# Pool logits of a MetaFormer block: group buffers doubled, a group's scaling, turning and shifting moved beside the steps of the next group

**Profiler page.** One profiled execution on the slowest core, in us unless ns is written; L12 is line 12 of the kernel. 1 busy time (PEld: TensorE's weight loads), 2 busy tenths in 40 slices (PEclk: granted clock), 3 DMA queues, 4 the chain that ended last, 5 costly groups with the idle time before them and its releaser, 6 DMA issues. The chain is left out here.

```text
span 11072.2 us, 227055 instructions
## 1 busy us (share of the span) xinstructions
PE 9175.7 (83%) x74360; PEld 5707.1 (52%) x74361; DVE 7021.0 (63%) x9766; ACT 5868.7 (53%) x7888; POOL 2900.5 (26%) x1766
## 2 busy tenths in 40 slices
PE   9888879999994999999999957999999998427427
PEld 6777765555541555555555524555555554326426
DVE  0776648888882777777777736777777777242242
ACT  2222223333322877887777737888888887221221
POOL 0000013333331333333333313333333433000000
PEclk9556679999996999999999968999999999669769
DMA  4222225555556222222222233322233222314415
GB/s 122 72 80 86 84 84 150 155 154 156 155 151 162 75 75 78 75 79 79 75 77 77 74 95 95 81 81 78 78 80 82 78 78 76 74 40 132 128 44 164
DMA packets 1467415, 1068.27 MB, mean 96 GB/s; under 512 B 963318, under 2 KB 1159238, under 8 KB 1466202
## 3 DMA queue, kind: packets, MB, share of 16 engines
q1 hardware_dynamic: 1386972, 951.18, 31.5%
q10 hardware_dynamic: 79872, 109.11, 3.4%
HBM read 765.02 MB, written 227.71 MB: 90 GB/s over the span
## 5 line engine op out<-in xcount | busy, mean ns | idle before, releaser
L1601 DVE SCALAR_TENSOR_TENSOR sa_prod<-sa_group,sa_hat_y 120x1536 f32<-120x1536 f32 x1024 | 1795.6, 1754 | 1280.5 <-PE sa_group L1322 1276.2
L1525 POOL TENSOR_TENSOR sa_moved<-sa_moved,sa_hat_y 120x1536 f32<-120x1536 f32 x512 | 1767.2, 3451 | 2495.8 <-ACT sa_moved L1413 2495.8
L1322 PE MATMUL sa_group<-sa_hat_x,sm_sel 32*120 32x512 f32 x9216 | 1751.8, 643 | 99.7 <-issue 86.4
L1360 PEld LDWEIGHTS sa_result<-sa_prod,sa_table 120*64 120x64 f32 x24576 | 1334.5, 137 | 587.5 <-issue 391.7
L1360 PE MATMUL sa_result<-sa_prod,sa_table 120*64 120x128 f32 x24576 | 1554.6, 276 | 0.0
L1466 ACT ACTIVATE sa_far<-sa_xy,sa_node_x 96x512 f32<-96x512 f32 x1548 | 1022.6, 708 | 0.0
L1413 ACT ACTIVATE sa_moved<-sa_group 120x1536 f32<-120x1536 f32 x512 | 743.3, 1452 | 491.7 <-PE sa_group L1322 491.7
L1590 DVE SCALAR_TENSOR_TENSOR sa_hat_x<-sa_far,sa_slope 96x1024 f32<-96x1024 f32 x772 | 934.7, 1211 | 0.1
L282 PE MATMUL pr_ppr<-pr_wc,pr_xs 64*128 64x128 f32 x4096 | 781.0, 434 | 149.3 <-DVE pr_pre L337 144.7
L1471 ACT ACTIVATE sa_slope<-sa_far,sa_slow_end 96x1024 f32<-96x1024 f32 x774 | 889.9, 1150 | 25.3
L1315 PE MATMUL sa_group<-sm_z,sm_om_w 97*96 97x512 f32 x1548 | 780.0, 643 | 77.6 <-DMA sm_om_w<-low_om_scratch 77.6
(11 more groups left out here) (330 smaller groups left out, 13240.8 us busy)
## 6 DMA issues: line engine op xcount, KB each, us to landing
sa_table<-table_scratch SPq DMA_DIRECT2D x774, 360.0 KB
pr_xs<-in_x SPq DMA_DIRECT2D x512, 128.0 KB, 2.6
ge_xd<-ge_x1T SPq DMA_DIRECT2D x512, 128.0 KB, 2.6
table_scratch<-su_wide SPq DMA_DIRECT2D x72, 648.0 KB
sm_z<-xr_scratch SPq DMA_DIRECT2D x262, 128.0 KB
sa_xa<-xr_scratch SPq DMA_DIRECT2D x258, 128.0 KB, 3.0
sa_xa<-x_scratch SPq DMA_DIRECT2D x258, 128.0 KB, 3.0
st_xs<-in_x SPq DMA_DIRECT2D x256, 128.0 KB, 2.6
```

What stands on the lines that cost most here:

```text
L1322: last = nc.tensor.matmul(group[0:KROWS, g, third, :], sel[strip, :], src(strip), start=True, stop=True)
L1360: last = nc.tensor.matmul(result[C * half:C * half + C, u, 0, P * (k % 2):P * (k % 2) + P], table[:, u, third, 2 * k + j, :], tokens[:, k] ...
L1525: pool.tensor_tensor(moved[:, k], moved[:, k], hat_y[:, u], ALU.mult).then_inc(prod_pool, 1)
L1601: nc.vector.scalar_tensor_tensor(out=prod[:, k].rearrange("p t n -> p (t n)"), in0=group[0:KROWS, g].rearrange("p t n -> p (t n)"), scalar ...
```

**Starting point.**

| what | value |
|---|---|
| median of three executions | 11251.5 us (11084.72, 11251.5, 11252.3) |
| the profiled execution, its own time | 11074.06 us |
| span of the profile | 11072.2 us |
| PE, DVE, ACT, POOL busy over the span | 9175.7, 7021.0, 5868.7, 2900.5 us |
| the phase of the change, first image | 9539 to 9809 us and its last turning |
| the same phase, second image | 10336 to 10607 us |

**Reference program.**

```python
def _ln_t(v, eps=1e-05):
    m = jnp.mean(v, axis=-1, keepdims=True)
    s = jnp.var(v, axis=-1, keepdims=True)
    return (v - m) / jnp.sqrt(s + eps)
...
t = _to_tokens(x)                      # 2 images x 65536 tokens x 64 channels
t = t + _L1_ffn_ref(_ln_t(t), ...)
...
# in _L1_ffn_ref, 32 experts:
logits = jnp.einsum('bsd,ed->bse', x, gate_w) + gate_b
probs = jax.nn.softmax(logits, axis=1)
vals, idx = jax.lax.top_k(probs.transpose(0, 2, 1), K)
```

**Patch.**

`raw`, `logit`, `var` and `sd` have two halves, taken in turn by group. ScalarE takes the square root of a group and goes straight on to the next group's steps; VectorE takes the reciprocal after the next group's first copy; GpSimd scales one half while the other fills; TensorE transposes group g-1 after the third step of group g; ScalarE writes the turned logits between the squares of the third and fourth step of group g. The last group is turned after the loop. The same instructions run, in another order; semaphores start from preset counts.

```diff
--- before.py
+++ after.py
@@ -1973,8 +1973,8 @@
         eps = s.sb("eps", [P, 1])
         xs = s.sb("xs", [P, 2 * G, N])
         sq = s.sb("sq", [P, 2, BLK, C])
-        var, sd = s.sb("var", [P, G * BLK]), s.sb("sd", [P, G * BLK])
-        raw, logit = s.sb("raw", [P, G, BLK, POOLS]), s.sb("logit", [P, G, BLK, POOLS])
+        var, sd = s.sb("var", [P, 2, G * BLK]), s.sb("sd", [P, 2, G * BLK])
+        raw, logit = s.sb("raw", [P, 2, G, BLK, POOLS]), s.sb("logit", [P, 2, G, BLK, POOLS])
         pc = s.ps("pc", [P, 2, 2, N])
         pg = s.ps("pg", [P, N])
         pt = s.ps("pt", [P, 2, N])
@@ -2010,15 +2010,24 @@
             pool.memset(eps[:, :], 1e-5).then_inc(zeroed, 1)
             pool.memset(wcg[:, :, :], 0.0).then_inc(zeroed, 1)
             pool.sem_inc(reduced, 2)
-            with pool.Fori(0, GRPS) as g:
-
-                pool.wait_ge(raw_ready, G * (g + 1))
-                pool.wait_ge(inverted, g + 1)
-
-                pool.wait_ge(t_mm, 2 * g)
-                at = g * G * BLK
-                pool.tensor_tensor(logit[:, :, :, :].rearrange("p u k e -> p (u k) e"), raw[:, :, :, :].rearrange("p u k e -> p (u k) e"),
-                                   mem["rstd"][:, bass.ds(at, G * BLK), None].to_broadcast([P, G * BLK, POOLS]), ALU.mult).then_inc(scaled, 1)
+            pool.sem_inc(scaled, 2)
+            with pool.Fori(0, GRPS // 2) as g2:
+                for par in range(2):
+                    g = 2 * g2 + par
+                    pool.wait_ge(raw_ready, 2 + G * (g + 1))
+                    pool.wait_ge(inverted, 2 + g + 1)
+                    pool.wait_ge(t_mm, 2 * g + 2)
+                    pool.tensor_tensor(logit[:, par].rearrange("p u k e -> p (u k) e"), raw[:, par].rearrange("p u k e -> p (u k) e"),
+                                       mem["rstd"][:, bass.ds(g * G * BLK, G * BLK), None].to_broadcast([P, G * BLK, POOLS]), ALU.mult
+                                       ).then_inc(scaled, 1)
+
+        def run(eng, first, both):
+
+            first(0, 0)
+            with eng.Fori(0, GRPS // 2 - 1) as g2:
+                both(2 * g2 + 1, 1)
+                both(2 * g2 + 2, 0)
+            both(GRPS - 1, 1)
 
         @block.tensor
         def _(pe):
@@ -2027,56 +2036,64 @@
             nc.tensor.matmul(pg[C:P, 0:POOLS], centre[0:C, 0:C], graw[:, :], start=True, stop=True).then_inc(w_mm, 1)
             pe.wait_ge(w_ready, 1)
 
-            def turn(g):
-
-                pe.wait_ge(scaled, g + 1)
+            pe.sem_inc(t_mm, 4)
+
+            def turn(g, par):
+                pe.wait_ge(scaled, 2 + g + 1)
                 for v in range(2):
-
-                    pe.wait_ge(t_copied, 2 * g + v)
+                    pe.wait_ge(t_copied, 2 * g + v + 1)
                     for n in range(4):
                         m = 4 * v + n
-                        last = nc.tensor.transpose(pt[:, v, n * P:n * P + P], logit[:, m // 2, 4 * (m % 2):4 * (m % 2) + 4, :].rearrange(
+                        last = nc.tensor.transpose(pt[:, v, n * P:n * P + P], logit[:, par, m // 2, 4 * (m % 2):4 * (m % 2) + 4, :].rearrange(
                             "p k e -> p (k e)"), ident[:, :])
                     last.then_inc(t_mm, 1)
 
-            with pe.Fori(0, GRPS // 2) as g2:
-                for u in range(2 * G):
-                    i = 2 * G * g2 + u
-                    pe.wait_ge(x_in[u], 32 * (g2 + 1))
-
-                    pe.wait_ge(squared, i - 1 if u >= 2 else 2 * G * g2)
-                    pe.wait_ge(raw_ready, i - 1 if u >= 2 else 2 * G * g2)
+            def steps(g, par, turned):
+                for u in range(G):
+                    i, at = G * g + u, G * par + u
+                    pe.wait_ge(x_in[at], 32 * ((g - par) // 2 + 1) if isinstance(g, int) else 16 * (g - par) + 32)
+                    pe.wait_ge(squared, i + 1)
+                    pe.wait_ge(raw_ready, i + 1)
                     for q in range(4):
-                        last = nc.tensor.matmul(pc[:, u % 2, q // 2, (q % 2) * WIDTH:(q % 2) * WIDTH + WIDTH], xs[:, u, q * P:q * P + P],
+                        last = nc.tensor.matmul(pc[:, u % 2, q // 2, (q % 2) * WIDTH:(q % 2) * WIDTH + WIDTH], xs[:, at, q * P:q * P + P],
                                                 wcg[:, :, :].rearrange("p h n -> p (h n)"), start=True, stop=True)
                     last.then_inc(c_mm, 1)
-                    if u == G + 1:
-                        turn(2 * g2)
-                turn(2 * g2 + 1)
+                    if u == 2 and turned:
+                        turn(g - 1, 1 - par)
+
+            run(pe, lambda g, par: steps(g, par, False), lambda g, par: steps(g, par, True))
+            turn(GRPS - 1, 1)
 
         @block.scalar
         def _(act):
             act.wait_ge(zeroed, 2)
             act.wait_ge(loads, LOADED)
 
+            act.sem_inc(t_copied, 2)
+            act.sem_inc(squared, 2)
+
             def copy_turned(g):
                 for v in range(2):
-                    act.wait_ge(t_mm, 2 * g + v + 1)
+                    act.wait_ge(t_mm, 4 + 2 * g + v + 1)
                     nc.scalar.activation(mem["logits"][:, bass.ds(g * G * 2 * P + v * N, N)], pt[:, v, :], ACT.Identity,
                                          bias=gate_b[:, :]).then_inc(t_copied, 1)
 
-            with act.Fori(0, GRPS) as g:
+            def steps(g, par, turned):
                 for u in range(G):
-                    act.wait_ge(raw_ready, G * g + u + 1)
+                    act.wait_ge(raw_ready, 2 + G * g + u + 1)
                     act.wait_ge(c_mm, 2 * G + G * g + u + 1)
-
                     act.wait_ge(reduced, G * g + u + 1)
                     nc.scalar.activation(sq[:, u % 2].rearrange("p (a k) c -> p a k c", a=2), pc[:, u % 2, :, 0:2 * WIDTH].rearrange(
                         "p a (k n) -> p a k n", k=4)[:, :, :, 0:C], ACT.Square).then_inc(squared, 1)
+                    if u == 2 and turned:
+                        copy_turned(g - 1)
                 act.wait_ge(reduced, 2 + G * (g + 1))
-                nc.scalar.activation(sd[:, :], var[:, :], ACT.Sqrt, bias=eps[:, :], scale=1.0 / C).then_inc(rooted, 1)
-                copy_turned(g)
-            act.wait_ge(t_copied, 2 * GRPS)
+                act.wait_ge(inverted, g + 1)
+                nc.scalar.activation(sd[:, par, :], var[:, par, :], ACT.Sqrt, bias=eps[:, :], scale=1.0 / C).then_inc(rooted, 1)
+
+            run(act, lambda g, par: steps(g, par, False), lambda g, par: steps(g, par, True))
+            copy_turned(GRPS - 1)
+            act.wait_ge(t_copied, 2 + 2 * GRPS)
 
         @block.vector
         def _(dve):
@@ -2085,18 +2102,28 @@
             for n, h in enumerate(halves):
                 last = nc.vector.tensor_copy(wcg[h, n, C:], pg[h, 0:POOLS])
             last.then_inc(w_ready, 1)
-            with dve.Fori(0, GRPS) as g:
+            dve.sem_inc(raw_ready, 2)
+            dve.sem_inc(inverted, 2)
+
+            def invert(g, par):
+                dve.wait_ge(rooted, g + 1)
+                nc.vector.reciprocal(mem["rstd"][:, bass.ds(g * G * BLK, G * BLK)], sd[:, par, :]).then_inc(inverted, 1)
+
+            def steps(g, par, inverting):
                 for u in range(G):
                     dve.wait_ge(c_mm, 2 * G + G * g + u + 1)
                     if u == 0:
-
-                        dve.wait_ge(scaled, g)
-                    nc.vector.tensor_copy(raw[:, u].rearrange("p (a k) e -> p a k e", a=2), pc[:, u % 2, :, 0:2 * WIDTH].rearrange(
+                        dve.wait_ge(scaled, g + 1)
+                    nc.vector.tensor_copy(raw[:, par, u].rearrange("p (a k) e -> p a k e", a=2), pc[:, u % 2, :, 0:2 * WIDTH].rearrange(
                         "p a (k n) -> p a k n", k=4)[:, :, :, C:]).then_inc(raw_ready, 1)
-                    dve.wait_ge(squared, G * g + u + 1)
-                    nc.vector.reduce_sum(var[:, u * BLK:u * BLK + BLK], sq[:, u % 2], AX.X).then_inc(reduced, 1)
-                dve.wait_ge(rooted, g + 1)
-                nc.vector.reciprocal(mem["rstd"][:, bass.ds(g * G * BLK, G * BLK)], sd[:, :]).then_inc(inverted, 1)
+                    if u == 0 and inverting:
+                        invert(g - 1, 1 - par)
+                    dve.wait_ge(squared, 2 + G * g + u + 1)
+                    nc.vector.reduce_sum(var[:, par, u * BLK:u * BLK + BLK], sq[:, u % 2], AX.X).then_inc(reduced, 1)
+
+            run(dve, lambda g, par: steps(g, par, False), lambda g, par: steps(g, par, True))
+            invert(GRPS - 1, 1)
+            dve.wait_ge(inverted, 2 + GRPS)
 
 
 def phase_pool_choose(nc, io, b, mem):
```

**After the run.** New time over old: 0.9735, so faster.

The changed kernel takes 0.9735 of the time of before (95% interval 0.9717 to 0.9753). Executions of either kernel come in a faster and a slower kind some 175 us apart, five and five before and four and six after, so the medians of all ten, 11168.1 and 10946.4 us, lie only 222 us apart where the faster ones (11075 to 11085 and 10770 to 10813 us), from which the ratio comes, lie 293 us apart. The profiled executions took 10790.4 and 11074.1 us. The forecast of 11045 us, a saving of about 200 us or 1.8%, had the side right and the size too small.

The account below looks back on a forecast made before the run. The phase was taken as bound by latency, not by an engine. Saving 32 x (16.9 - 10.2) = 214 us, less about 7 us an image, gave 200 us; likeliest time 11045 us, range 10855 to 11085 us.

Parts of the forecast that it names:

- the phase is bound by latency: The changed phase, run once per image: 16 groups take 270 us, with no engine busy for even 60% of it.
- nothing outside it moves: Rest of the kernel: no time outside the changed phase was expected to change.
- the term of the new gap: Between a group's last square and the next group's first: ScalarE's load, root, reload and square, about 3.5 us.
- The forecast's 10.2 us a group: Expected group time after the change, clock nearer to full; 9.4 us at full clock, 12.1 at the lower.
- The old gap: Before the change, from a group's last square to the next group's first: 9.41 us, all in series.
- The clock: TensorE's granted clock over the phase: 0.73 before, expected nearer to full with fuller work and gaps of about 2 us.
- The strongest way to the other side: Clock stays low, GpSimd's scaling slows VectorE: groups 13 us or more, gain about 110 us, 11140 us; slower: 0.01.
- The two writes: ScalarE's writes fit mostly into its idle 1.22 us before the fourth square; 0.4 us a group sticks out.
- The last group's end: End of each image's phase: the last group's closing work stays exposed, about 7 us an image.

**Why the prediction was right in its side and too small in its size.**

**The main cause** of the 2.65% is the order of the work. In the kernel before, the root, the reciprocal, the scaling, the turning and the writes of a group stood in series ahead of the next group's first square: 11.2 us in the mean from square to square against 1.82 within a group. With the change it is 1.84. With the table loads gone and TensorE's clock near full but the old order kept, the phase took 224.5 us an image; with the new order too it took 130.5. So the order, added last, gives 94 of the 148 us an image, 63%, and the loads and the clock the other 54. The kernel with loads gone and clock filled was executed once, but both its images say the same (94.0 and 93.0 us).

Added first, with the loads kept, it gives 106, part of it through a granted clock that rises from 0.72 to 0.84 (with the loads put back into the changed kernel the phase took 172.3 us). The doubled buffers, ScalarE's order and TensorE's order changed together, and no run parts them. An estimate for the last: with loads gone and clock filled the gap was 8.92 us in the groups where TensorE turned ahead of the next steps and 7.44 us in the others, which makes some 12 us of the 94.

**That the phase is bound by latency, and that nothing outside it moves,** held: the two phases gained 148 and 149 us, 297 together, and the whole kernel about 293.

**The step that failed** is the term of the new gap. The forecast kept a load of 1.28, a root of 0.3 and a reload of 1.28 in it, as the trace of before had them. The kernel after loads a table once an image, and its gap is 1.83 us where the sum had 3.5. With the loads put back it is 3.65, so the rest of the term was sized well. The cause is in the loop: before, each round of the compiled loop over groups loaded a table ahead of its first square and another ahead of the root. The change writes the first group ahead of the loop; the loop is then entered with the root's table, in which the squares and the writes also run, and it holds no load. That the place of the first group decides is shown; how the compiler chooses is a reading of the traces. Writing the first group ahead of ScalarE's loop alone, with nothing else of the change, removed the loads and 28 us an image. Putting them back into the changed kernel with a one-column Exp cost 41.8 us in the first image and 39 in the second, 81 us; the same instruction as a Square cost 0.4 and 0.5 us. The phases gained 297 us where 200 were forecast; these 81 are most of the missing 97.

The Trainium skill, "ScalarE: Activation LUTs", section "Table sets: the hidden batching unit", says that tables are loaded as sets of functions and that cheap functions, identity among them, are in every set. By that the writes need no table of their own, and the trace agrees. That the square runs in the root's set too, the trace shows: 1 load for 64 squares, 16 roots and 32 writes.

**The forecast's 10.2 us a group** came out for a kernel that keeps its loads. With them put back it is 10.24 us from root to root in the mean of the first image: 9.08 once, where the clock stayed full (9.4 were forecast for that), and 10.2 to 10.3 in the 14 others, where part of the work ran at the lower level; the granted clock is 0.84. The forecast took its 10.2 by judgement from between 9.4 at full clock and 12.1 at the lower one, and no sum led to it, so its closeness is in part luck. The two phases then save 106 and 110 us, 216 together, where 200 us were forecast: the rest of the sum was 16 us too small. Without the loads a group takes 7.49 us, which is four rounds of copy, square and reduction and 0.2 us for the writes. (The forecast's 11045 us lies 6.5 us below its own sum, 11251.5 less 200.)

**The old gap** was read from one group's end as 9.41 us. In every second group it was 12.7 us, and the mean was 11.2. The sum was hardly hurt, since it went by 16.9 us a group, near the 17.1 us that lie from root to root in the mean.

**The clock** was put as a doubt about the size, and it is one part of it. Before, TensorE's matmuls stood still for up to 5.7 us at a group's end, the granted clock of the phase was 0.72, and two steps' matmuls behind the turning took 4.90 us. With its idle stretches filled and nothing else changed they took 2.84 us, the clock was 0.97 and the phases lost 22 and 21 us. The Trainium skill, "TensorE: Matmul & The Clock Gate", Part 1, says that the clock is halved after the engine has been idle and comes back with sustained work; the runs agree.

**The strongest way to the other side** had GpSimd's scaling slow VectorE and the clock stay low. Neither came. The reduction takes 0.69 us beside the scaling (9648.47) as it does without it (9646.64), the scaling keeps its 1.91 us, and the clock is 1.00 in the steady middle.

**The two writes** were charged with 0.4 us for what sticks out. They take 1.26 us, and the fourth square starts 2.03 us behind the third (9651.47 and 9653.50) where steps are 1.82 us apart: 0.2 us. **The last group's end** was charged with 7 us an image; in the trace of after it is 5.3 us from the last root (9677.05) to the end of the last write (9682.36).

**What to carry to other kernels.**

When a group's closing work stands in series ahead of the next group's first step, read the gap between the last step of one group and the first of the next, over several groups, since they can alternate, and compare its mean with the spacing of steps. The difference times the number of gaps is about what the deferral can give, if the buffers have two halves: here (11.2 - 1.82) x 15 = 141 us an image by this estimate, and 148 were measured with all side effects. Before adding up what an engine keeps in its order, look whether a term of it belongs to the loop's shape and not to the work: here the table loads in a compiled loop went when one round was written ahead of it. And a shorter idle stretch pays a second time if it keeps TensorE's clock up.

**What the runs showed of the hardware.**

- Two table loads a group cost 1.76 us a group in the old order, less than twice 1.28, since the first lay beside 0.75 us that ScalarE waits without it. In the new order they cost 1.6 us in the group where TensorE's clock stayed full and 2.8 in the 14 where it fell (9.08 and 10.33 us against 7.49), with an idle stretch of 2.07 us in TensorE.
- A table load begins 0.01 us behind the square ahead of it and the root starts 0.02 us behind the load (9654.22 + 0.60, 9654.83 + 1.28, 9656.13 in the kernel before). The Trainium skill, "ScalarE: Activation LUTs", section "What ACT_TABLE_LOAD costs", adds a drain of about 1380 ns to each switch; here none shows, taking the loads away gave back no more than their own 1.28 us each, and the measurement decides.
- Filling matmuls are a usable probe: 240 of them an image (1120 matmul records in place of 640, two for each) raised the granted clock of the phase from 0.72 to 0.97 and made the phase 21.6 us shorter.
